# Soft mixture of experts after attention: slot logits computed once with slots on rows, combine weights formed there

### Which function is being tuned?

```python
def _L0_ffn_ref(x, phi, w1, b1, w2, b2):     # x (8, 544, 192), phi (4, 256, 192)
    logits = jnp.einsum('bnd,esd->bnes', x, phi)
    dispatch = jax.nn.softmax(logits, axis=1)                              # over the 544 tokens
    combine = jax.nn.softmax(logits.reshape(B, N, E * S), axis=-1).reshape(B, N, E, S)   # over the 1024 slots
    slots = jnp.einsum('bnd,bnes->besd', x, dispatch)
    h = jax.nn.gelu(jnp.einsum('besd,edh->besh', slots, w1) + b1[None, :, None, :])
    y = jnp.einsum('besh,ehd->besd', h, w2) + b2[None, :, None, :]
    return jnp.einsum('besd,bnes->bnd', y, combine)

h = _L0_tok_ref(x, freq_bands, W)            # sin and cos features of the positions, then a product
h = jnp.concatenate([h, txt], axis=1)        # 512 + 32 = 544 tokens of 192
h = h + _L0_attn_ref(_layernorm(h), w_qkv, w_o)
return h + _L0_ffn_ref(_layernorm(h), phi, w1, b1, w2, b2)
```

### What does the change do?

The logits are computed once, as eight units L with 128 slots on rows and all 544 tokens along the free axis (five terms by two halves of 272 columns). The units LT and CT, the copy of the logits with tokens on rows, its maxima and its exponential are gone. Each L unit gives its maximum over tokens (DVE), an unchanged copy for combine (ACT, for two of the units DVE), and the dispatch exponential (ACT). All scaling by 1/sum is on POOL. The largest logit of each token is taken in three steps: two DVE reductions over the slot tiles (`highest`, read with a stride), the transposes MT with a reduction, and the transposes MB of a broadcast column, which put the maximum of each token on all 128 partitions. POOL subtracts it, ACT takes the exponential behind the last H unit, and the row sums come as column 192 of O, from a column of ones beside y. SL is now issued tile by tile between the DT units and starts with the first half while later tiles are still converted, MT, MB and the second half of DT lie between H units, TR lies before the last two Y units, and the high and low parts of the normalised rows are made at TR.

The main lines that are added, in the order of the file (lines that are taken out stand in the listing above; the declarations and the set-up before the loop are left out):

```diff
+    order = [("L", m) for m in range(NM)]
+    order += [("DT", 0, 0), ("DT", 1, 0), ("SL", 0, 0, 0), ("DT", 2, 0), ("SL", 0, 0, 1), ("DT", 3, 0), ("SL", 0, 0, 2),
+              ("DT", 4, 0), ("SL", 0, 0, 3), ("SL", 0, 0, 4)]
+    order += [("SL", 1, 0, t) for t in range(NTILE)]
+    order += [("MT",), ("DT", 0, 1), ("DT", 1, 1), ("H", 0, 0), ("MB",), ("DT", 2, 1), ("H", 0, 1), ("DT", 3, 1),
+              ("DT", 4, 1), ("H", 1, 0)]
+    order += [("SL", 0, 1, t) for t in range(NTILE)] + [("H", 1, 1)] + [("SL", 1, 1, t) for t in range(NTILE)]
+    order += [("Y", 0), ("H", 2, 0), ("H", 2, 1), ("Y", 1), ("H", 3, 0), ("H", 3, 1), ("TR", 0), ("TR", 1),
+              ("Y", 2), ("Y", 3)]
+    return order + [("O", t) for t in range(NTILE)]
...
+        comb = sb("ff_comb", [P, NM + 1, NTILE * P])
...
+        dt1 = sb("ff_dt1", [P, NTILE, HS], F32R)
+        dt_low = sb("ff_dt_low", [P, NTILE, HS], F32R)
...
+        dve_logits = (2, 5)
...
+            before = units[(k - back) % NU]
+            it = -1 if k < back else 0
+            kind = before[0]
+            if kind == "L":
+                disp_exp.wait(pe, b, before[1] + 1 + it * disp_exp.per)
+                if before[1] in dve_logits:
+                    dve_logit_out.wait(pe, b, dve_logits.index(before[1]) + 1 + it * dve_logit_out.per)
+            else:
+                tally = {"TR": tr_l, "DT": dt_low_out, "SL": sl_l, "MT": mc_ok, "MB": mcs_ok, "H": hid_ok, "Y": y_ok,
+                         "O": fin_ok}[kind]
+                tally.wait(pe, b, nth[before] + it * tally.per)
...
+                for m in range(NM):
+                    rd_ok.wait(pool, b, m + 1)
+                    take_wait(pool, ln.taken)
+                    pool.tensor_scalar(disp[:, m, 0:N], disp[:, m, 0:N], rd[:, m:m + 1], None,
+                                       ALU.mult).then_inc(scaled_ok.sem, 1)
+                mcs_ok.wait(pool, b, 1)
+                for m in range(NM):
+                    pool.tensor_tensor(comb[:, m, 0:N], comb[:, m, 0:N], mcs[:, :],
+                                       ALU.subtract).then_inc(shifted_ok.sem, 1)
                 ln.scale(pool, b)
...
+            def rows_high(b):
+                ln.hn_ok.wait(act, b, NTILE)
+                for t in range(NTILE):
+                    act.activation(hn_h[:, t, :], hn[:, t, :], ACT.Copy).then_inc(hn_high.sem, 1)
...
                     if kind == "TR":
                         high(b, u)
+                        if u[1] == 1:
+                            rows_high(b)
                     elif kind == "L":
                         m = u[1]
+                        if m in dve_logits:
+                            dve_logit_out.wait(act, b, dve_logits.index(m) + 1)
                         maxd.wait(act, b, m + 1)
+                        if m in act_logits:
+                            act.activation(comb[:, m, 0:N].rearrange("p (a n) -> p a n", a=2),
+                                           slot(u).rearrange("p (a n) -> p a n", a=2)[:, :, 0:HALF],
+                                           ACT.Copy).then_inc(act_logit_out.sem, 1)
+                        act.activation(disp[:, m, 0:N].rearrange("p (a n) -> p a n", a=2),
+                                       slot(u).rearrange("p (a n) -> p a n", a=2)[:, :, 0:HALF], ACT.Exp,
+                                       bias=nmd[:, m:m + 1], accum_out=sumd[:, m:m + 1]).then_inc(disp_exp.sem, 1)
                     elif kind == "DT":
                         t, a = u[1:]
+                        full.wait(act, b, done_at[u])
+                        act.activation(dispatch(t, a), slot(u)[:, 0:HS], ACT.Copy).then_inc(dt_out.sem, 1)
+                    elif kind == "SL" and u[3] == NTILE - 1:
                         cs = slice(u[2] * HS, (u[2] + 1) * HS)
+                        full.wait(act, b, done_at[u[:3]])
+                        act.activation((s1h if u[1] else s0h)[:, cs], slot(u[:3])[:, 0:HS],
+                                       ACT.Copy).then_inc(sl_h.sem, 1)
+                    elif kind == "MB":
+                        full.wait(act, b, done_at[u])
+                        act.activation(mcs[:, :], slot(u)[:, 0:N], ACT.Copy).then_inc(mcs_ok.sem, 1)
...
+                    for m in (range(NM) if u == ("H", NE - 1, 1) else ()):
+                        shifted_ok.wait(act, b, m + 1)
+                        act.activation(comb[:, m, 0:N], comb[:, m, 0:N], ACT.Exp).then_inc(comb_ok.sem, 1)
...
+            def rows_low(b):
+                for t in range(NTILE):
+                    hn_high.wait(dve, b, t + 1)
+                    dve.tensor_tensor(hn_l[0:TQ[t], t, :], hn[0:TQ[t], t, :],
+                                      hn_h[0:TQ[t], t, :].bitcast(F32), ALU.subtract).then_inc(hn_low.sem, 1)
+            def inverse(b, m):
+                disp_exp.wait(dve, b, m + 1)
+                dve.reciprocal(rd[:, m:m + 1], sumd[:, m:m + 1]).then_inc(rd_ok.sem, 1)
+            def highest(b, ms, dst):
+                for m in ms:
+                    if m < NM:
+                        logit_wait(dve, b, m)
+                    else:
+                        top_ok.wait(dve, b, 1)
+                dve.tensor_reduce(dst, comb[:, ms[0]:ms[-1] + 1, 0:N].rearrange("p m n -> p n m"), AXX,
+                                  ALU.max).then_inc(top_ok.sem, 1)
...
                     kind = u[0]
                     if kind == "TR":
                         low(b, u)
+                        if u[1] == 1:
+                            rows_low(b)
                     elif kind == "L":
+                        m = u[1]
+                        full.wait(dve, b, done_at[u])
+                        halves = slot(u).rearrange("p (a n) -> p a n", a=2)[:, :, 0:HALF]
+                        dve.tensor_reduce(nmd[:, m:m + 1], halves, AXXY, ALU.max, negate=True).then_inc(maxd.sem, 1)
+                        if m in dve_logits:
+                            dve.tensor_copy(comb[:, m, 0:N].rearrange("p (a n) -> p a n", a=2),
+                                            halves).then_inc(dve_logit_out.sem, 1)
+                        if m > 0:
+                            inverse(b, m - 1)
+                        if m == 6:
+                            highest(b, range(4), comb[:, NM, 0:N])
                     elif kind == "DT":
                         t, a = u[1:]
                         dt_out.wait(dve, b, nth[u])
                         dve.tensor_tensor(dt_low[:, t, :], slot(u)[:, 0:HS], dispatch(t, a).bitcast(F32),
                                           ALU.subtract).then_inc(dt_low_out.sem, 1)
+                        if a == 0 and t == 0:
+                            inverse(b, NM - 1)
+                        if u == ("DT", NTILE - 1, 0):
+                            highest(b, range(4, NM + 1), top[:, 0:N])
+                    elif kind == "SL" and u[3] == NTILE - 1:
                         cs = slice(u[2] * HS, (u[2] + 1) * HS)
                         dst, hi = ((s0l, s0h), (s1l, s1h))[u[1]]
+                        sl_h.wait(dve, b, nth[u[:3]])
+                        dve.tensor_tensor(dst[:, cs], slot(u[:3])[:, 0:HS], hi[:, cs].bitcast(F32),
                                           ALU.subtract).then_inc(sl_l.sem, 1)
+                    elif kind == "MT":
+                        full.wait(dve, b, done_at[u])
+                        dve.tensor_reduce(mc[:, :], slot(u)[:, 0:NTILE * P].rearrange("p (t n) -> p t n", n=P), AXX,
+                                          ALU.max).then_inc(mc_ok.sem, 1)
+                    elif kind == "Y":
                         e = u[1]
+                        full.wait(dve, b, done_at[u])
+                        if e == 0:
+                            dve.memset(y[:, :, D:D + 1], 1.0)
                         for st in range(2):
+                            last = dve.tensor_tensor(y[:, 2 * e + st, 0:D], slot(u)[:, st * D:(st + 1) * D],
                                                      b2[:, e, :], ALU.add)
                         last.then_inc(y_ok.sem, 1)
                     elif kind == "O":
                         t, tq = u[1], TQ[u[1]]
+                        full.wait(dve, b, done_at[u])
+                        dve.reciprocal(rc[0:tq, t:t + 1], slot(u)[0:tq, D:D + 1]).then_inc(rc_ok.sem, 1)
+                        rc_ok.wait(dve, b, t + 1)
...
                     kind = u[0]
+                    unit = u[:3]
+                    out = slot(unit)
+                    if kind != "SL" or u[3] == 0:
+                        slot_free(pe, b, unit)
                     if kind == "TR":
                         last = transposes(b, u)
                     elif kind == "L":
+                        ms = slice(u[1] * P, (u[1] + 1) * P)
+                        if u[1] == 0:
                             tr_l.wait(pe, b, 0)
+                        terms = ((phi0h, x0h), (phi0h, x0l), (phi0l, x0h), (phi1s, x1h), (phi1s, x1l))
+                        for j, (lhs, rhs) in enumerate(terms):
```

(136 more changed lines are left out.)

139 lines of the change are left out of this document (34 added, 105 removed).

### What does the profiler show before the change?

The page is one execution under the profiler, slowest core; times in us unless marked ns, Lnnn a source line. Parts: engine busy times, 40 slices in busy tenths (PEclk is TensorE's granted clock), DMA queues, the critical chain, the costliest instruction groups (busy, mean ns, idle before and its releaser), DMA issues. The chain is left out here.

```text
span 2632.1 us, 50631 instructions
## 1 busy us (share of the span) xinstructions
PE 2463.6 (94%) x16424; PEld 2228.4 (85%) x16424; DVE 1775.5 (67%) x3345; ACT 1479.1 (56%) x3125; POOL 238.1 (9%) x371
## 2 busy tenths in 40 slices
PE   8999999977989999899999989999789999999999
PEld 8999999976878878788887878878668988898888
DVE  8988888855767767577676767767664355435543
ACT  4444444425767767677676767767564354435442
POOL 0000000000111111111111110111210011001000
PEclk9999999998999999999999999999989999999999
DMA  3000000012212222121221212122310000000000
GB/s 120 20 20 20 16 20 20 8 54 65 57 44 56 53 52 65 44 64 45 57 52 44 65 44 65 44 57 60 96 47 7 6 0 6 6 6 0 6 6 6
DMA packets 52332, 100.43 MB, mean 38 GB/s; under 512 B 9264, under 2 KB 13872, under 8 KB 50864
## 3 DMA queue, kind: packets, MB, share of 16 engines
q1 hardware_dynamic: 52144, 98.11, 14.4%
HBM read 26.49 MB, written 3.34 MB: 11 GB/s over the span
## 5 line engine op out<-in xcount | busy, mean ns | idle before, releaser
L228 PE MATMUL tok_acc<-tok_w,tok_feat 128*128 128x192 f32 x3456 | 565.5, 327 | 10.5 <-ACT tok_feat L183 10.5
L228 PEld LDWEIGHTS tok_acc<-tok_w,tok_feat 128*128 128x128 f32 x3456 | 564.0, 191 | 11.7 <-issue 10.5
L673 DVE TENSOR_REDUCE at_negmax<-at_slot 128x1 f32<-128x544 f32 (+1 forms) x480 | 341.8, 712 | 149.4 <-PE at_slot L781 148.2
L680 DVE TENSOR_TENSOR at_pt_l<-at_bank,at_pt_h 128x512 fp32r<-128x512 f32 (+3 forms) x672 | 364.0, 554 | 77.4 <-ACT at_pt_h L585 67.0
L578 ACT ACTIVATE at_prob<-at_slot,at_negmax 128x544 f32<-128x544 f32 (+1 forms) x480 | 341.5, 711 | 129.8 <-DVE at_negmax L673 128.7
L585 ACT ACTIVATE at_pt_h<-at_bank 128x512 fp32r<-128x512 f32 (+3 forms) x672 | 317.8, 488 | 116.0 <-PE at_bank L802 98.5
L802 PE MATMUL at_bank<-at_ident,at_prob 128*128 128x128 f32 (+1 forms) x1920 | 294.0, 275 | 31.4 <-DVE at_pt_l L680 29.0
L802 PEld LDWEIGHTS at_bank<-at_ident,at_prob 128*128 128x128 f32 (+1 forms) x1920 | 205.1, 131 | 71.4 <-issue 62.8
L541 POOL TENSOR_TENSOR h<-at_scaled,h 128x192 f32 (+1 forms) x288 | 162.7, 593 | 1132.9 <-ACT at_scaled L605 1132.9
L779 PE MATMUL at_slot<-at_k_s,at_q_s 128*128 128x272 f32 (+1 forms) x960 | 225.6, 317 | 22.5 <-issue 16.4
L183 ACT ACTIVATE tok_feat<-tok_turn 128x1024 f32<-128x1024 f32 x96 | 101.6, 1058 | 233.4 <-PE tok_acc L228 215.2
(11 more groups left out here) (181 smaller groups left out, 4300.7 us busy)
## 6 DMA issues: line engine op xcount, KB each, us to landing
at_k_s<-at_qk_h SPq DMA_DIRECT2D x196, 136.0 KB, 2.4
at_q_s<-at_qk_h SPq DMA_DIRECT2D x98, 136.0 KB, 2.3
at_q_s<-at_q_l SPq DMA_DIRECT2D x98, 136.0 KB, 2.4
at_q_z<-at_qk_h SPq DMA_DIRECT2D x98, 136.0 KB, 2.4
tok_x<-in_x_dram SPq DMA_DIRECT2D x40, 256.0 KB, 2.7
tok_w<-in_w_tok_dram SPq DMA_DIRECT2D x4, 1152.0 KB, 9.7
out_dram<-h SPq DMA_DIRECT2D x8, 384.0 KB, 2.7
at_prob<-in_w_qkv_dram SPq DMA_DIRECT2D x2, 1152.0 KB, 6.6
```

Of the source, the lines that this page charges most:

```text
L228: last = pe.matmul(acc[t][:, 0:D], feat[:, s, kind, jj, t * P:(t + 1) * P], w[:, k, :], start=(k == 0), stop=(k == NKU - 1))
L673: dve.tensor_reduce(negmax[0:tq, n, i:i + 1], slot_view(slot_of[step], tq, HALF), AXXY, ALU.max, negate=True).then_inc(max_ok.sem, 1)
L680: last = dve.tensor_tensor(dst, src, high.bitcast(F32), ALU.subtract)
```

### How fast was the old version?

| what | value |
|---|---|
| timed median | 2633.13 us |
| profiled execution, its own time | 2633.86 us |
| span of that execution | 2632.1 us |
| PE busy | 2463.6 us (94%) |
| DVE busy | 1775.5 us (67%) |
| ACT busy | 1479.1 us (56%) |
| POOL busy | 238.1 us (9%) |
| transposes L1274, 128x128 | mean 276 ns, 1.09 us for ten |
| matmuls L1238, 128x256 moving | 3.59 us for thirty |
| ACT exponential with sum, L1092, 128x544 | mean 712 ns |
| ACT exponential L1119, 128x1024 | mean 1141 ns |
| ACT copy L1086, 128x256 | mean 411 ns |
| ACT table load | mean 1283 ns |
| POOL scaling L961, 128x544 | mean 1748 ns |

### What happened to the run time?

Change in run time: +2.3%.

The changed kernel takes 2693.64 us (median, 2692.58 to 2694.82) against 2632.84 us in the same job: a ratio of 1.0231, interval 1.0213 to 1.0249. It is 60.8 us slower.

The account below looks back on a forecast made before the run. TensorE was taken to bound the expert phase: about 74 us of issue plus 14.5 us idle, 88.7 to 89.5 us a batch; 5 to 11 us more over eight batches and longer set-up gave 2640 us, between 2608 and 2668.

Parts of the forecast that it names:

- What TensorE no longer does: TensorE, per batch: transposes worth 8.7 us go, 1.1 us come back, logits take 10.2 us instead of 11.7; 9.2 us less.
- Where the waits arise: New TensorE idle time in the expert phase's longer chain of work, together about 14.5 us a batch.
- a wait ahead of the first slot product: Before SL begins, the first reduction, last exponential, DT copy and subtraction leave TensorE some 6 us idle.
- its slot ahead of the second: The second reduction delays the subtraction that frees the slot for the second SL group: 3 us more.
- small ones among the H units: DT and H units wait for gelus in the slot ring: about 2 us a batch.
- the price of the reductions: VectorE's two big reductions: 2.3 to 2.9 us for 4 x 544 elements, some 3 us for 5 x 544.
- TensorE's work was added up at full clock: TensorE in the expert phase: about 74 us of issue per batch left after the removals.
- The wait ahead of O: Behind the last H, ScalarE and VectorE need about 12 us against 9 us of TensorE work: 3.5 us idle.
- The strongest way to the other side: If ScalarE and VectorE keep up, a batch waits at most 9 us: 83 us, kernel about 2592; faster 0.32.

### Why was the prediction wrong?

**The main cause of the measured outcome.** The maximum of each token over all slots now needs two large VectorE reductions per batch, 3.91 and 4.79 us, and both stand in VectorE's queue ahead of work that TensorE waits for. With both reading one tile in place of four and five, and nothing else changed, the kernel took 2614.1 us: 79.6 us less than the changed kernel (2693.6) and 18.8 us less than the kernel before (2632.9). That run no longer subtracts the true maximum, so it shows what the reductions cost and is no kernel to keep. With the reductions this short the change wins by 0.7%; at their real length they turn it into a loss of 60.8 us. Part of what they cost is their own length, and part is the clock that TensorE loses in the waits: with TensorE kept at work in the waits by matmuls without use, the same step from four and five tiles to one took only 52.1 us away (2656.0 to 2603.9). So about 52 of the 80 us are waiting and about 27 are the clock.

In the prediction's own sum the failure stands in another place. It added 74 us of TensorE work and 14.5 us of idle time a batch, 88.5 us. Measured were 81.15 us of busy TensorE and 14.35 us of idle time, 95.5 us. The idle time came out right only because two errors in it cancel, and the 7 us that were missing are all in TensorE's own time, most of it work at half the clock.

**What TensorE no longer does: right.** The prediction took 8.7 us of transposes out of each batch, put 1.1 us back, and made the logits 1.5 us cheaper. Six of the eight logit units took 7.53 us in the chain, 1.26 us each against about 1.27 forecast. The smaller work is real: with one tile per reduction and TensorE kept at work a batch took 84.1 us in place of 88.1. The sum itself does not close: 85.3 us of busy time less 9.2 us are 76.1, not the 74 with which the prediction went on. In that last run TensorE was busy for 80.8 us of a batch; 23 filling matmuls at 0.234 us are 5.4 us of it, so its own work at full clock is 75.4 us, between the two.

**Where the waits arise: right. Their sum: right by luck.** The prediction named a wait ahead of the first slot product, one for its slot ahead of the second, small ones among the H units, and one ahead of O: 6, 3, 2 and 3.5 us, together 14.5. The trace shows 6.6 (5.85 and 0.71 in two waits) with 0.4 more at the first DT, 4.4, 0.7 and 2.3 us, 14.35 in all. That total agrees by luck. With neighbouring elements in the reductions, which gave them about the length that the prediction had put down (2.42 and 2.98 us), TensorE was idle for only 10.8 us of a batch. So some 3.7 us too much were put down for the rest, at the H units, at the end of the batch and around the first reduction; the real reductions, together 3.3 us longer, made up for it.

**The first step that failed: the price of the reductions.** They were priced at 2.3 to 2.9 and about 3 us from one of 544 elements in 717 ns, a reduction that reads neighbouring elements. The new ones read with 640 elements between the operands of one output, and took 3.91 and 4.79 us; one more tile of 544 elements cost 0.88 us, 1.6 ns an element. With the same numbers of elements and outputs but neighbours in the row they took 2.42 and 2.98 us, 0.56 us per further tile or 1.0 ns an element, just what the prediction had written. So it is the stride and not the number of outputs. That edit alone brought the kernel to 2653.6 us, inside the predicted range of 2608 to 2668. The Trainium skill, page "SBUF — State Buffer", section "Door 1: The DMA port swizzle", says that accesses which cross to a new 16-byte line pay a penalty, and that four fp32 values fit in one; a stride of 2560 bytes crosses at every element. The measured ratio of 1.6 per element agrees with a penalty; that the lines are its cause no run here separates.

**The second step that failed: TensorE's work was added up at full clock.** The prediction left 74 us of work per batch, priced from a kernel whose clock was 1.00 in the same stage. The trace has 81.15 us of busy TensorE in a batch of 95.5 us, at a mean clock of 0.91. Against the 75.4 us of the same work at full clock, 5.8 us of this are the clock; the other 1.4 us are work that the sum had left out. Right behind the wait of 5.85 us the clock was 0.51 for 6.3 us, right behind the wait of 4.42 us it was 0.51 for 3.1 us, and in the first 3.6 us of O, behind 2.27 us of wait, it was 0.64: the level of 1.2 GHz in place of 2.4 for nearly all of the first two stretches and most of the third. Slot products of 512 columns started 0.43 us apart there and 0.24 us apart later. With matmuls without use in the waits the clock was 1.00 in the batch and the kernel took 2656.0 us, 37.7 less; the two reductions took 0.17 and 0.25 us longer there, so that the clock alone is worth somewhat more. The prediction neither priced the clock nor named it as a risk, though it had itself put 6 us of idle time in a row into TensorE's path. The Trainium skill, page "TensorE: Matmul & The Clock Gate", section "Part 1: The HAM clock gate", gives the same two levels and 426.7 ns between cold matmuls of 512 columns; the 0.43 us here agree. It also warns that an idle TensorE is put back to the low level; here the clock fell behind the waits and stayed at 1.00 when they were filled.

**Both causes taken away.** With neighbouring elements and filled waits together, the changed kernel took 2626.1 us. It is a probe, since its maximum is taken over other logits, but in its durations it is the kernel that the prediction had in effect computed; it wrote 2640. The 14 us between are covered by what it had put down too high for the waits at the H units (2 us against 0.7 a batch) and at O (3.5 against 2.3), 20 us in eight batches. TensorE's own work takes part of that back: 83.1 us busy in a batch less 34 filling matmuls of 0.234 us are 75.2 us, against the 74 of the sum. So the miss of 53.6 us is 67.5 us of these two causes less 14 us. Taken one after the other they are 38 us of clock and 30 of stride, or 40 of stride and 28 of clock; they overlap, because a shorter wait can also lose less clock: with neighbouring elements the slot products behind the first wait, now 4.37 us, started 0.43 us apart for 3 us in place of 6.3.

**The wait ahead of O: right in kind.** Making the row parts of the next batch behind y took 24.3 us away: per batch 1.66 us of wait, and 1.67 us of O, whose 80 products took 13.31 us in place of 14.98 at a clock that now stayed full. It is a smaller loss than that of the reductions.

**The strongest way to the other side.** The prediction saw the kernel at 2592 us if no more than 9 us a batch were waited. The run nearest to it, one tile and filled waits, had 8.8 us a batch idle or filled and took 2603.9 us, at 84.1 us a batch in place of the 83 forecast. And only seven of the eight batches gained these 4 us: the first, from its first transpose to its last product, took 103.8 us against 104.5 before.

### What carries over to other kernels?

When work is taken off the engine that bounds a kernel and its data then come through a longer chain, write down the queue of each other engine in order and look for what stands ahead of the instruction that the bounding engine waits for; a long operation whose result is needed only later belongs behind it (no run here tried that order). Price an operation from a row with the same access pattern, not only the same count of elements, since a strided read here cost 1.6 times a contiguous one. And an idle stretch put into TensorE's path may have to be charged twice, once for itself and once for the matmuls behind it at half the clock: here the second charge was 5 to 6 us a batch beside 14 us of waits. It came behind the waits of 5.85 and 4.42 us, behind that of 2.27 us in seven of the eight batches, and not behind that of 0.71 us.

### What did the hardware show unexpectedly?

- The same wait of 2.3 us ahead of O did not always cost the clock. In the changed kernel the 80 products of O took 13.31 us in the first batch and 14.98 us in the other seven. With unit stride in the reductions three of the eight batches had 14.98 us and five 13.3, from the third batch on in turns; with one tile per reduction all eight had 13.3 us. The wait was 2.27 us in all of them; what decides was not tried. Two batches in a row with unit stride:

```profile
2272.10 13.30 PE ff_slot L1344 x80
...
2361.45 14.99 PE ff_slot L1344 x80
```

- A VectorE reduction of 2176 elements took 4.08 us with the filling matmuls and 3.91 without, that of 2720 took 5.04 against 4.79; with neighbouring elements it was 2.42 and 2.98 us both ways. Each value holds in all eight batches. Why only the strided ones grow was not tried.
- The two-input subtraction on POOL (128x544, mean 1373 ns) was quicker than the scaling there with one tensor and one value per row (1645 ns).
